# An SSM block with a mixture of experts on eight cores: down projections as plain fp32 matmuls in place of three split products

## The chip, the cores and the metric

One Trainium2 chip; the program runs on 8 of its cores, and no core talks to another. The metric is the device time of one execution in microseconds (us), that of the slowest core. TensorE appears as PE (matmuls) and PEld (its weight loads), VectorE as DVE, ScalarE as ACT, GpSimd as POOL, SyncE as SP.

## The reference

`x` is 4 x 256 x 256 fp32. First a selective state-space block over the context is added to it (its convolution, step sizes, scan over 256 tokens and gate; this change leaves it as it is). Then comes the part that matters here, on the normalized `x` (512 features wide inside, 256 outside):

```python
def _swiglu(x, gw, uw, dw):
    return jax.nn.silu(x @ gw) * (x @ uw) @ dw
shared_out = _swiglu(x, shared_gate_w, shared_up_w, shared_down_w)
probs = jax.nn.softmax(x @ wg.T, axis=-1)
topw, sel = jax.lax.top_k(probs, 2)
...
for e in range(8):
    out = out + _swiglu(x, gate_w[e], up_w[e], down_w[e]) * expert_w[:, e:e + 1]
return out + shared_out
```

## The kernel before, in words

**Split over cores.** A core owns 128 tokens (half a batch row). Every core computes all nine experts (the shared one first) for its own tokens, with the tokens on the 128 partitions. The first half of the program, up to about 59 us of the profile, is the state-space block. The second half is the expert part, in which `i` counts the experts.

**Matrices.** Every expert has three matrices of 128 x 1024 fp32 (512 KB): gate, up, down, 27 in all. `ORDER`, from `use_order`, fixes one order for all engines: gate and up of expert i, then down of expert i-2. `n` is a matrix's place in it. SP loads them in that order (L306) into a ring of `RAW` = 8 raw buffers: five of their own (`w_raw`), three in the space of `diag_a`, which the state-space block uses first. From the ninth on, a load waits for the subtraction that frees its buffer.

**Split products.** A matmul of fp32r operands goes through TensorE once, with reduced precision. So each matrix is split: ACT copies it to fp32r (`split_hi`, L559, `w_hi`), and POOL (`split_lo`, L755) or DVE (L808) computes the rest, `w_raw - w_hi`, into `w_lo`. `ON_VECTOR` names the places whose rest DVE computes: 11 of 27; POOL has 16. Nine pairs (`SPLIT`) form a ring. The input of gate and up is split likewise once (`xc_hi`, `xc_lo`), and a projection (`project`, L504) is three products of two 128x512 matmuls each, into one bank of PSUM.

**One expert's path.** ACT makes the tanh of the gate (L681; its tile is named `drive`). DVE multiplies it with the gate (L1070, "gated") and with the up projection and the token's routing weight (L1078, "hid"; its tile is named `decay_win`). TensorE transposes hid in four pieces (`turn`, L516). ACT copies the transpose to fp32r (L691, `hid_hi`) and DVE takes the rest (L1084, `hid_lo`). `down` (L533) is three products of four 128x256 matmuls, adding to one PSUM tile over all experts. TensorE goes through `project` gate, `project` up, `turn(i-1)`, `down(i-2)` for every i: one step below is one such round. L1094 adds the sum to the residual, and SP stores it.

**Routing.** Top-2 weights are a chain of small DVE instructions on 128x8 or 128x1 tiles (`routes`, L1034 to L1061). DVE runs it in pieces between the first experts' work: L1034 and L1035, then after gated(0) L1039 and L1041, then after gated(1) all from L1045 to L1061. hid(1) needs its result; hid(0), of the shared expert, doesn't.

**What sets the order.** Every engine runs its own list in order; semaphores link them. ACT makes six `w_hi` ahead of the expert part (`BEFORE`), then up to three for every i, one ahead of and two behind the copy of the transposed hid. POOL runs its subtractions in one loop after the state-space work. DVE takes its own at the end of iteration i while their place is under `BEFORE + SPLIT_AHEAD + KINDS * i`.

Of the kernel before, what the change touches and what calls it, by code (L numbers as in the profile page):

```python
# [92 lines left out]
def build(nc, xz, xo, params, dt_w, weights, out):  # L105
    with ExitStack() as stack:
# [179 lines left out]
        def lo_ready(n):

            if n in ON_VECTOR:
                return lo_vector, sum(m in ON_VECTOR for m in range(n + 1))
            return lo_pool, sum(m not in ON_VECTOR for m in range(n + 1))  # L290
# [21 lines left out]
        def _(pe):  # L312
# [206 lines left out]
            def down(i):  # L519

                n = PLACE[i, DOWN]
                s = n % SPLIT
# [4 lines left out]
                for a, (h, w) in enumerate(todo):
                    if w is w_lo:
                        pe.wait_ge(*lo_ready(n))
                    if h is hid_lo:  # L530
                        pe.wait_ge(hid_lo_done, i + 1)
                    for c in range(IC):
# [618 lines left out]
```

## Time and profile before

| what | us |
|---|---|
| kernel time, median of 3 runs | 117.58 (116.6 to 118.12) |
| profiled execution, span of its slowest core (core 1) | 115.6 |
| spans of all eight cores | 109.8 to 115.6 |
| span of core 6 | 114.2 |
| mean busy time of core 1: PE / DVE / POOL / ACT | 91.4 / 97.0 / 74.5 / 63.6 |

The span runs from the first to the last instruction of a core. The profiled execution has no time of its own beside it; the kernel time is taken in other executions and also holds what lies around the span. The profile is that of core 1 unless another is named.

### The profile page before, as it was taken

How to read it: one execution, taken by the hardware profiler on the slowest of the kernel's cores; microseconds unless marked ns; L12 is line 12 of the kernel's file. 1: busy time of each engine (PE TensorE's matmuls, PEld its weight loads, DVE VectorE, ACT ScalarE, POOL GpSimd, SP SyncE). 2: the span in 40 equal slices, each digit the busy share in tenths (PEclk: the TensorE clock that was granted, in tenths of full speed). 3: DMA queues.
4: the chain of work that ended last, by engine and by line, in shares of the span. 5: the costliest groups of instructions: out<-in, count | busy, mean ns of one | idle time of the engine just before them, and what ended most of it. 6: DMA issues, size and time to landing. Idle time of an engine off the chain costs nothing.

```text
span 115.6 us, 1414 instructions; the slowest of 8 cores (109.8 to 115.6 us)
## 1 busy us (share of the span) xinstructions
PE 91.4 (79%) x449; PEld 69.4 (60%) x449; DVE 97.0 (84%) x134; ACT 63.6 (55%) x114; POOL 74.5 (64%) x58
## 2 busy tenths in 40 slices
PE   5399779899179996845169999947999999982990
PEld 2044425466076986732048778817897988952990
DVE  0079999999999999999994999999999934999521
ACT  4059483899904995000045778973597449950220
POOL 4028897078279999999930526895756918999000
PEclk9999995999855587799555799996899999998599
DMA  2998910000000490055000079956889998100001
GB/s 69 200 278 286 343 47 0 0 0 9 3 0 0 146 393 9 0 181 181 0 0 0 0 248 330 346 170 251 205 271 289 244 349 336 57 0 0 0 3 45
DMA packets 4761, 15.29 MB, mean 132 GB/s; under 512 B 521, under 2 KB 1170, under 8 KB 4754
## 3 DMA queue, kind: packets, MB, share of 16 engines
q1 hardware_dynamic: 4482, 14.94, 39.2%
q10 hardware_dynamic: 272, 0.26, 1.1%
q8 instruction: 3, 0.05, 0.2%
q14 instruction: 4, 0.03, 0.1%
HBM read 15.07 MB, written 0.13 MB: 131 GB/s over the span
## 4 chain that ended last, share of the span: by engine, by line
DVE 57%; issue 14%; DMA 13%; PE 10%; ACT 2%; DVEq 0%; ACTq 0%
DVE w_lo L808 12%; DVE drive L926 11%; DMA diag_a<-weights 9%; PE bank L533 5%; DMA par<-params 4%; DVE xc L995 4%; DVE drive L1070 3%; PE bank L504 2%; DVE hid_lo L1084 2%; DVE part L934 2%; DVE conv L831 2%; DVE decay_win L1078 2%; DVE drive L906 2%; DVE u L838 2%; DVE xo_sum L989 2%
## 5 line engine op out<-in xcount | busy, mean ns | idle before, releaser
L755 POOL TENSOR_TENSOR w_lo<-w_raw,w_hi 128x1024 fp32r<-128x1024 f32 x10 | 29.0, 2918 | 6.4 <-ACT w_hi L559 6.4
L755 POOL TENSOR_TENSOR w_lo<-diag_a,w_hi 128x1024 fp32r<-128x1024 f32 x6 | 15.5, 2579 | 11.0 <-ACT w_hi L559 11.0
L559 ACT CAST w_hi<-w_raw 128x1024 fp32r<-128x1024 f32 x18 | 18.4, 1047 | 1.0 <-DMA w_raw<-weights 1.0
L808 DVE TENSOR_TENSOR w_lo<-w_raw,w_hi 128x1024 fp32r<-128x1024 f32 x8 | 15.1, 1910 | 0.0
L504 PE MATMUL bank<-w_lo,xc_hi 128*128 128x512 f32 x36 | 12.0, 416 | 1.5 <-DVE w_lo L808 1.5
L764 POOL TENSOR_TENSOR handed<-fade,du_t 128x512 f32<-128x512 f32 x6 | 10.1, 1686 | 4.7 <-ACT du_t L660 3.5
L504 PE MATMUL bank<-w_hi,xc_hi 128*128 128x512 f32 x36 | 12.8, 436 | 0.0
L926 DVE TENSOR_TENSOR_SCAN drive<-decay,drive 128x516 f32<-128x516 f32 x6 | 12.8, 2168 | 0.0
L316 PE MATMUL bank<-filler 128*128 128x512 bf16 (+2 forms) x31 | 10.4, 471 | 2.8 <-POOL filler L699 1.3
L504 PE MATMUL bank<-w_hi,xc_lo 128*128 128x512 f32 x36 | 12.2, 421 | 0.0
L409 PE MATMUL bank<-par,part 128*128 128x128 f32 x44 | 9.2, 379 | 3.5 <-DVE part L934 2.8
L559 ACT CAST w_hi<-diag_a 128x1024 fp32r<-128x1024 f32 x9 | 9.3, 1046 | 3.3 <-DMA diag_a<-weights 3.3
L409 PEld LDWEIGHTS bank<-par,part 128*128 128x128 f32 x44 | 8.2, 282 | 4.0 <-DVE part L934 3.2
L691 ACT CAST hid_hi<-bank 128x512 fp32r<-128x512 f32 x9 | 5.3, 588 | 9.7 <-PE bank L516 9.7
L393 PEld LDWEIGHTS bank<-b_before,handed 128*128 128x128 f32 x48 | 7.7, 242 | 4.6 <-issue 4.0
L393 PE MATMUL bank<-b_before,handed 128*128 128x1 f32 x48 | 7.5, 280 | 3.3 <-DVE drive L914 3.3
L504 PEld LDWEIGHTS bank<-w_lo,xc_hi 128*128 128x128 f32 x36 | 7.2, 203 | 3.6 <-DVE w_lo L808 2.0
L1070 DVE SCALAR_TENSOR_TENSOR drive<-drive,bank 128x512 f32<-128x512 f32 x9 | 6.1, 678 | 3.4 <-ACT drive L681 3.4
L516 PE MATMUL bank<-par,decay_win 128*128 128x128 f32 x36 | 6.5, 310 | 3.0 <-DVE decay_win L1078 3.0
L504 PEld LDWEIGHTS bank<-w_hi,xc_lo 128*128 128x128 f32 x36 | 7.3, 203 | 1.8
L668 ACT CAST xc_hi<-bank 128x128 fp32r<-128x128 f32 x2 | 0.5, 266 | 14.2 <-PE bank L481 14.2
L681 ACT ACTIVATE drive<-bank,half_scale 128x512 f32<-128x512 f32 x9 | 6.2, 689 | 3.8 <-PE bank L504 3.8
(135 smaller groups left out, 202.2 us busy)
## 6 DMA issues: line engine op xcount, KB each, us to landing
w_raw<-weights SPq DMA_DIRECT2D x18, 512.0 KB, 7.2
diag_a<-weights SPq DMA_DIRECT2D x9, 512.0 KB, 8.2
par<-params SPq DMA_DIRECT2D x1, 262.5 KB, 4.9
xz_sb<-xz ACTq DMA_DIRECT2D x1, 256.0 KB, 5.7
par<-params SPq DMA_DIRECT2D x1, 237.5 KB, 6.2
xo_sb<-xo SPq DMA_DIRECT2D x1, 128.0 KB, 5.5
out<-result SPq DMA_DIRECT2D x1, 128.0 KB, 1.7
dtw<-dt_w SPq DMA_DIRECT2D x1, 9.0 KB
```

What stands on the lines that cost most here:

```text
L316: nc.tensor.matmul(bank_of[:, 0:cols], filler[:, 0:P], filler[:, 0:cols], start=True, stop=True)
L393: mm = nc.tensor.matmul(ps_handed[:, j * NG + n:j * NG + n + 1], handed[j % 2][:, n, :], b_before[:, (g + 1) * NG + n:(g + 1) * NG + n + 1 ...
L409: mm = nc.tensor.matmul(ps_y[k][:, 0:P], part[g % 2][:, k, n, :], ident, start=False, stop=((g, k) in SUM_ORDER[-KH:] and n == terms - 1), ...
L504: mm = nc.tensor.matmul(out_bank[:, :], x[:, k, :], w[s][:, k * I:(k + 1) * I], start=(t == 0), stop=(t == len(todo) - 1))
L516: mm = nc.tensor.transpose(ps_hid[i % 2][:, c * P:(c + 1) * P], hid[i % 2][:, c * P:(c + 1) * P], ident)
L559: nc.scalar.copy(w_hi[n % SPLIT][:, :], w_raw[n % RAW]).then_inc(w_hi_done, 1)
L681: nc.scalar.activation(tanh_g[i % 2], ps_gate[i % 2][:, :], ACT.Tanh, scale=half_scale[:, :]).then_inc(tanh_done, 1)
L755: nc.gpsimd.tensor_tensor(w_lo[n % SPLIT][:, :], w_raw[n % RAW], w_hi[n % SPLIT][:, :].bitcast(F32), ALU.subtract).then_inc(lo_pool, 1)
L764: nc.gpsimd.tensor_tensor(handed[j % 2][:, :, :], fade[j % 2][:, :, :], du_t[:, k * P:(k + 1) * P].unsqueeze(1).to_broadcast([P, NG, P]), ...
L808: nc.vector.tensor_tensor(w_lo[n % SPLIT][:, :], w_raw[n % RAW], w_hi[n % SPLIT][:, :].bitcast(F32), ALU.subtract).then_inc(lo_vector, 1)
L926: nc.vector.tensor_tensor_scan(both, decay[g][:, k, :, :].rearrange("p n t -> p (n t)"), both, 0.0, ALU.mult, ALU.add).then_inc(scan_done, 1)
L1070: nc.vector.scalar_tensor_tensor(out=gated[i % 2], in0=tanh_g[i % 2], scalar=1.0, in1=ps_gate[i % 2][:, :], op0=ALU.add, op1=ALU.mult).the ...
```

## The change

The nine down matrices leave the split scheme. SP loads each into one of four buffers of its own (`w_whole`), and from the fifth on the load waits for the down projection four experts back. `down` is four plain fp32 matmuls of 128x256 straight from that buffer, with the transposed hid copied to fp32 by ACT (`hid_t`). DVE's `hid_lo` goes, and nine of 27 copies to `w_hi` and subtractions to `w_lo` go. The 18 gate and up matrices keep theirs; `j` counts them (`TURN`), the raw ring of eight and the ring of pairs, now seven, run over j. DVE has 5 of the 18 subtractions (j in 2, 7, 10, 13, 16), POOL 13.

```diff
-SPLIT = 9
+SPLIT = 7
...
-ON_VECTOR = {n for n in range(MATS) if n in (2, 7) or 8 <= n < MATS - 1 and n % 2 == 0}
+SPLITS = [n for n, (_, m) in enumerate(ORDER) if m != DOWN]
+TURN = {n: j for j, n in enumerate(SPLITS)}
+WHOLE = 4
+ON_VECTOR = {2, 7, 10, 13, 16}
...
             for n, (i, m) in enumerate(ORDER):
 
-                if n == RAW_OWN:
+                if m == DOWN:
+                    if i >= WHOLE:
+                        sp.wait_ge(mat_used, PLACE[i - WHOLE, DOWN] + 1)
+                    sp.dma_start(w_whole[i % WHOLE][:, :], weights[EXPERTS[i], m]).then_inc(whole_in[i % WHOLE], 16)
+                    continue
+                j = TURN[n]
+                if j == RAW_OWN:
                     sp.wait_ge(afade_done, SUMMED * KH)
-                if n >= RAW:
-                    sp.wait_ge(*lo_ready(n - RAW))
-                sp.dma_start(w_raw[n % RAW], weights[EXPERTS[i], m]).then_inc(w_in[n % RAW], 16)
+                if j >= RAW:
+                    sp.wait_ge(*lo_ready(j - RAW))
+                sp.dma_start(w_raw[j % RAW], weights[EXPERTS[i], m]).then_inc(w_in[j % RAW], 16)
...
             def down(i):
 
-                n = PLACE[i, DOWN]
-                s = n % SPLIT
-                pe.wait_ge(w_hi_done, n + 1)
-                pe.wait_ge(hid_hi_done, i + 1)
-                low_terms = [(hid_hi, w_lo), (hid_lo, w_hi)]
-                todo = [(hid_hi, w_hi)] + (low_terms if i else low_terms[::-1])
-                for a, (h, w) in enumerate(todo):
...
+                pe.wait_ge(whole_in[i % WHOLE], 16 * (i // WHOLE + 1))
+                pe.wait_ge(hid_t_done, i + 1)
+                for c in range(IC):
+                    mm = nc.tensor.matmul(ps_out[:, 0:H], hid_t[i % 2][:, c, :], w_whole[i % WHOLE][:, c * H:(c + 1) * H],
...
-                    if split < min(MATS, BEFORE + ROUND_AHEAD + KINDS * i):
+                    if split < min(len(SPLITS), BEFORE + ROUND_AHEAD + 2 * i):
...
-            for n in range(MATS):
-                if n not in ON_VECTOR:
-                    split_lo(n)
+            for j in range(len(SPLITS)):
+                if j not in ON_VECTOR:
+                    split_lo(j)
...
-                if i >= 1:
-                    dve.wait_ge(hid_hi_done, i)
-                    if i >= 3:
-                        dve.wait_ge(mat_used, PLACE[i - 3, DOWN] + 1)
-                    nc.vector.tensor_tensor(hid_lo[(i - 1) % 2][:, :, :],
...
-                    while split and split[0] < BEFORE + SPLIT_AHEAD + KINDS * i:
+                    while split and split[0] < BEFORE + SPLIT_AHEAD + 2 * i:
```

The changed file's line numbers are lower by 2 to 12 for the same code: the two subtractions are L743 on POOL and L796 on DVE there, gated is L1058, hid L1066.

**POOL, its subtractions around the first experts.** `w_raw0`, `w_raw1` and so on are the raw buffers, `w_hi` and `w_lo` the pairs. Before, behind the sixth subtraction of its list (matrix n = 6) come those of n = 9, 11, 13:

```order
L755 TENSOR_TENSOR w_lo5<-diag_a,w_hi5 128x1024
L755 TENSOR_TENSOR w_lo6<-diag_a,w_hi6 128x1024
L755 TENSOR_TENSOR w_lo0<-w_raw1,w_hi0 128x1024
L755 TENSOR_TENSOR w_lo2<-w_raw3,w_hi2 128x1024
L755 TENSOR_TENSOR w_lo4<-diag_a,w_hi4 128x1024
L755 TENSOR_TENSOR w_lo6<-diag_a,w_hi6 128x1024
L755 TENSOR_TENSOR w_lo8<-w_raw1,w_hi8 128x1024
```

and now, behind that of j = 6, those of j = 8, 9, 11:

```order
L743 TENSOR_TENSOR w_lo5<-diag_a,w_hi5 128x1024
L743 TENSOR_TENSOR w_lo6<-diag_a,w_hi6 128x1024
L743 TENSOR_TENSOR w_lo1<-w_raw0,w_hi1 128x1024
L743 TENSOR_TENSOR w_lo2<-w_raw1,w_hi2 128x1024
L743 TENSOR_TENSOR w_lo4<-w_raw3,w_hi4 128x1024
L743 TENSOR_TENSOR w_lo5<-w_raw4,w_hi5 128x1024
L743 TENSOR_TENSOR w_lo0<-diag_a,w_hi0 128x1024
```

Behind n = 6 the places 7 and 8 were DVE's, so that POOL's next was n = 9. Now only j = 7 is DVE's there, and POOL's next are j = 8 and j = 9, two in a row. In ACT's list the copies of j = 8 and 9 stand where those of n = 8 and 9 stood: behind the tanh of expert 1, one ahead of the copy of the transposed hid(0) and one behind it.

**DVE, from the last routing instruction on.** Before, after the routing weights (`wts`) and hid(1), came the rest of the transposed hid and two subtractions:

```order
L1061 SCALAR_TENSOR_TENSOR wts<-both,small,prob 128x8
L1078 SCALAR_TENSOR_TENSOR decay_win<-drive0,wts,bank5 128x512
L1084 TENSOR_TENSOR hid_lo0<-bank6,hid_hi0 128x512
L808 TENSOR_TENSOR w_lo7<-diag_a,w_hi7 128x1024
L808 TENSOR_TENSOR w_lo8<-w_raw0,w_hi8 128x1024
L1070 SCALAR_TENSOR_TENSOR drive0<-drive0,bank0 128x512
L1078 SCALAR_TENSOR_TENSOR decay_win<-drive0,wts,bank4 128x512
L1084 TENSOR_TENSOR hid_lo1<-bank7,hid_hi1 128x512
L808 TENSOR_TENSOR w_lo1<-w_raw2,w_hi1 128x1024
L808 TENSOR_TENSOR w_lo3<-w_raw4,w_hi3 128x1024
```

and now one subtraction (j = 7) and then the next gated:

```order
L1049 SCALAR_TENSOR_TENSOR wts<-both,small,prob 128x8
L1066 SCALAR_TENSOR_TENSOR decay_win<-drive0,wts,bank5 128x512
L796 TENSOR_TENSOR w_lo0<-diag_a,w_hi0 128x1024
L1058 SCALAR_TENSOR_TENSOR drive0<-drive0,bank0 128x512
L1066 SCALAR_TENSOR_TENSOR decay_win<-drive0,wts,bank4 128x512
L796 TENSOR_TENSOR w_lo3<-w_raw2,w_hi3 128x1024
L1058 SCALAR_TENSOR_TENSOR drive0<-drive0,bank1 128x512
L1066 SCALAR_TENSOR_TENSOR decay_win<-drive0,wts,bank5 128x512
L1058 SCALAR_TENSOR_TENSOR drive0<-drive0,bank0 128x512
L1066 SCALAR_TENSOR_TENSOR decay_win<-drive0,wts,bank4 128x512
```

The `hid_lo` rows are gone, and one subtraction stands where there were two. The routing instructions ahead of these rows stand in the same order as before.

## Rows read from the trace of the kernel before

**Rows 1.** Windows, 82 to 92 us: busy us and instructions by engine, clock, DMA.
```profile
82.00:92.00 10.00, 10.00 (x62) 8.73 (x61) 9.89 (x12) 6.64 (x9) 7.54 (x3) 1.00 0.92 248
```

**Rows 2.** Timeline, PE, two neighbouring turns: start us, us, line, tiles, shapes.
```profile
84.97 0.60 PE L516 MATMUL bank<-par,decay_win 128*128 128x128 f32 x4
...
89.62 0.60 PE L516 MATMUL bank<-par,decay_win 128*128 128x128 f32 x4
```

**Rows 3.** Timeline, PE, the last two products of one down.
```profile
90.53 0.64 PE L533 MATMUL bank<-w_lo,hid_hi 128*128 128x256 f32 x4
...
91.00 0.64 PE L533 MATMUL bank<-w_hi,hid_lo 128*128 128x256 f32 x4
```

**Rows 4.** Timeline, PE, plain fp32 matmuls and what follows them.
```profile
12.76 0.70 PE L337 MATMUL bank<-u,par 128*128 128x256 f32 x2 [0.48 <-DVE u L838]
...
13.30 0.52 PE L340 MATMUL bank<-par,u 128*128 128x16 f32 x4
...
22.57 1.10 PE L382 MATMUL bank<-diag_a,after 128*128 128x512 f32 x2
...
23.50 0.39 PE L358 MATMUL bank<-rows,sel 128*128 128x128 bf16 x4
...
50.07 1.16 PE L409 MATMUL bank<-par,part 128*128 128x128 f32 x8 [1.49 <-DVE part L934]
```

**Rows 5.** Timeline, PE: waits in brackets; turns; the result.
```profile
77.40 0.74 PE L504 MATMUL bank<-w_lo,xc_hi 128*128 128x512 f32 x2 [1.53 <-DVE w_lo L808]
...
78.78 1.11 PE L516 MATMUL bank<-par,decay_win 128*128 128x128 f32 x4 [0.64 <-DVE decay_win L1078]
...
106.11 1.11 PE L516 MATMUL bank<-par,decay_win 128*128 128x128 f32 x4 [2.37 <-DVE decay_win L1078]
...
109.51 0.60 PE L516 MATMUL bank<-par,decay_win 128*128 128x128 f32 x4
...
113.06 0.42 DVE L1094 TENSOR_TENSOR result<-bank,x 128x256 f32<-128x256 f32 x1 [1.60 <-PE bank L533]
```

**Rows 6.** Timeline, DVE while POOL subtracts.
```profile
45.08 11.30 POOL L755 TENSOR_TENSOR w_lo<-w_raw,w_hi 128x1024 fp32r<-128x1024 f32 x4
...
52.11 1.98 DVE L989 TENSOR_TENSOR xo_sum<-xo_sum,y_sum 128x1 f32<-128x1 f32 x1
...
54.33 0.21 DVE L992 TENSOR_SCALAR mean<-y_sum,xo_sum 128x1 f32<-128x1 f32 x1
...
64.76 2.40 POOL L755 TENSOR_TENSOR w_lo<-diag_a,w_hi 128x1024 fp32r<-128x1024 f32 x1 [6.04 <-ACT w_hi L559]
...
65.15 2.03 DVE L1039 SCALAR_TENSOR_TENSOR pick<-shifted,par 128x8 f32<-128x8 f32 x1
```

**Rows 7.** Page, groups: busy us, mean ns of one; DVE's subtractions from w_raw.
```profile
L808 DVE TENSOR_TENSOR w_lo<-w_raw,w_hi 128x1024 fp32r<-128x1024 f32 x8 | 15.1, 1910 | 0.0
```

**Rows 8.** Timeline, DVE, second half of the routing and the product behind it.
```profile
68.68 0.22 DVE L1045 SCALAR_TENSOR_TENSOR rest<-par,small,prob 128x8 f32<-128x8 f32 x1
...
69.33 0.21 DVE L1050 SCALAR_TENSOR_TENSOR pick<-rest,small,par 128x8 f32<-128x8 f32 x1
...
69.98 0.22 DVE L1058 SCALAR_TENSOR_TENSOR both<-par,small,one 128x8 f32<-128x8 f32 x1
...
70.50 0.75 DVE L1078 SCALAR_TENSOR_TENSOR decay_win<-drive,wts,bank 128x512 f32<-128x512 f32 x1
```

**Rows 9.** Timeline of core 6, the same place: ACT, DVE and the turn behind it.
```profile
69.04 1.04 ACT L559 CAST w_hi<-w_raw 128x1024 fp32r<-128x1024 f32 x1
...
69.78 0.22 DVE L1045 SCALAR_TENSOR_TENSOR rest<-par,small,prob 128x8 f32<-128x8 f32 x1
...
70.78 1.05 ACT L559 CAST w_hi<-w_raw 128x1024 fp32r<-128x1024 f32 x1
...
71.61 0.75 DVE L1078 SCALAR_TENSOR_TENSOR decay_win<-drive,wts,bank 128x512 f32<-128x512 f32 x1
...
72.88 0.60 PE L516 MATMUL bank<-par,decay_win 128*128 128x128 f32 x4
```

More of the change, by code:

```diff
@@ L117, in build @@
         xo_sb = sb("xo_sb", [P, H])
+        w_whole = [sb(f"w_whole{i}", [P, MAT]) for i in range(WHOLE)]
         w_hi = [sb(f"w_hi{i}", [P, MAT], F32R) for i in range(SPLIT)]
@@ L215, in build @@
         hid = [flat(decay[0], i) for i in range(2)]
-        hid_hi = [sb(f"hid_hi{i}", [P, IC, P], F32R) for i in range(2)]
-        hid_lo = [sb(f"hid_lo{i}", [P, IC, P], F32R) for i in range(2)]
+        hid_t = [sb(f"hid_t{i}", [P, IC, P]) for i in range(2)]
         result = sb("result", [P, H])
@@ L244, in build @@
         w_in = [sem(f"w_in{i}") for i in range(RAW)]
+        whole_in = [sem(f"whole_in{i}") for i in range(WHOLE)]
         out_stored = sem("out_stored")
@@ L282, in build, with lo_ready @@
         tanh_done, gated_done, hid_done = sem("tanh_done"), sem("gated_done"), sem("hid_done")
-        hidt_done, hid_hi_done, hid_lo_done = sem("hidt_done"), sem("hid_hi_done"), sem("hid_lo_done")
+        hidt_done, hid_t_done = sem("hidt_done"), sem("hid_t_done")
         result_done = sem("result_done")
[L286 to L290, printed above, removed]
+        def lo_ready(j):
+            if j in ON_VECTOR:
+                return lo_vector, sum(m in ON_VECTOR for m in range(j + 1))
+            return lo_pool, sum(m not in ON_VECTOR for m in range(j + 1))
         block = stack.enter_context(nc.Block())
@@ L519, in down @@
             def down(i):
-                n = PLACE[i, DOWN]
-                s = n % SPLIT
-                pe.wait_ge(w_hi_done, n + 1)
-                pe.wait_ge(hid_hi_done, i + 1)
-                low_terms = [(hid_hi, w_lo), (hid_lo, w_hi)]
-                todo = [(hid_hi, w_hi)] + (low_terms if i else low_terms[::-1])
-                for a, (h, w) in enumerate(todo):
[L528 to L532, printed above, removed]
-                        mm = nc.tensor.matmul(ps_out[:, 0:H], h[i % 2][:, c, :], w[s][:, c * H:(c + 1) * H],
-                                              start=(i == 0 and a == 0 and c == 0),
-                                              stop=(i == STEPS - 1 and a == len(todo) - 1 and c == IC - 1),
-                                              skip_group_check=True)
+                pe.wait_ge(whole_in[i % WHOLE], 16 * (i // WHOLE + 1))
+                pe.wait_ge(hid_t_done, i + 1)
+                for c in range(IC):
+                    mm = nc.tensor.matmul(ps_out[:, 0:H], hid_t[i % 2][:, c, :], w_whole[i % WHOLE][:, c * H:(c + 1) * H],
+                                          start=(i == 0 and c == 0), stop=(i == STEPS - 1 and c == IC - 1),
+                                          skip_group_check=True)
                 mm.then_inc(mat_used, 1)
@@ L690, in _ @@
                             act.wait_ge(mat_used, PLACE[i - 3, DOWN] + 1)
-                        nc.scalar.copy(hid_hi[(i - 1) % 2][:, :, :],
-                                       ps_hid[(i - 1) % 2][:, :].rearrange("p (c t) -> p c t", c=IC)).then_inc(hid_hi_done, 1)
-                    if split < min(MATS, BEFORE + ROUND_AHEAD + KINDS * i):
+                        nc.scalar.copy(hid_t[(i - 1) % 2][:, :, :],
+                                       ps_hid[(i - 1) % 2][:, :].rearrange("p (c t) -> p c t", c=IC)).then_inc(hid_t_done, 1)
+                    if split < min(len(SPLITS), BEFORE + ROUND_AHEAD + 2 * i):
                         split_hi(split)
@@ L1024, in _ @@
             dve.wait_ge(post_link, 4)
-            split = [n for n in range(MATS) if n in ON_VECTOR]
+            split = sorted(ON_VECTOR)
             def route(ins):
```

8 lines of the change are left out of this document (3 added, 5 removed).

## The prediction

> **What bounds the kernel now.** I looked first at the windows of the expert part. In a quiet stretch TensorE is busy all the time at the full granted clock, 1.00 or 2.4 GHz, and DVE nearly so [rows 1]. Two neighbouring turns lie 89.62 - 84.97 = 4.65 us apart [rows 2]: that is a step, and TensorE sets it. Then I read the timeline for places where TensorE isn't busy. On core 1 there are two groups [rows 5]. At 77.40 the up projection of expert 3 has waited 1.53 us for a subtraction on DVE, and the turn behind it 0.64 us for hid. At 106.11 a turn has waited 2.37 us. After each the clock is low for a while: turn to turn is 84.97 - 78.78 = 6.19 us in place of 4.65, a loss of 1.5 us [rows 2, 5].
>
> Why does DVE come late? POOL and DVE stand in each other's way. While POOL ran four subtractions from 45.08 to 56.38, a DVE addition of one element per partition took 1.98 us, from 52.11 to 54.09. At 65.15 L1039, on 8 elements, took 2.03 us and ended at 67.18, when POOL's subtraction ended (64.76 + 2.40 = 67.16) [rows 6]. Its like, L1045, L1050 and L1058, take 0.22 us while POOL is idle [rows 8]. All of these read two SBUF tiles. So a DVE instruction with two SBUF inputs that comes while POOL subtracts waits until that subtraction ends. L1070 and L1078 read PSUM for one input and don't show it.
>
> **The change, part by part.** *PE, the products of down.* Before, a product of four 128x256 matmuls takes 91.00 - 90.53 = 0.47 us, and there are three: 1.41 us [rows 3]. Now there are four plain fp32 matmuls. The trace has no four in a row of this shape. The nearest is 128x512: 23.50 - 22.57 = 0.93 us from its start to the next work, so 0.465 us for half the columns, 1.86 us for a down. From above, a single 128x256, its exposed weight load included, takes 13.30 - 12.76 = 0.54 us: 2.16 us. From below, eight instructions of 128 columns took 1.16 us; if twice the columns cost no more, a down is 1.16 us, a gain of 0.25 us [rows 4]. I take 1.86, the row nearest in kind: +0.45 us. The step becomes 4.65 + 0.45 = 5.10 us, and nine downs cost 9 x 0.45 = +4.1 us, all of it on the path where TensorE is the bound.
>
> The weight loads speak against this part too. The Trainium skill (TensorE: Matmul & The Clock Gate, Weight-path perf modes — Fast Weight Load (FWL) and DoubleRow) says that the fast weight load is not on for fp32. By the row of the eight instructions, loads and matmuls together take 0.15 us each, less than the 0.23 us of a 256-column one, so the load stays hidden. Were it not, each down would take the upper bound of 2.16 us and the sum below would be 2.7 us longer.
>
> *DVE and POOL, what goes.* DVE loses nine `hid_lo` and six subtractions, POOL three. That removes what was late at 77.40: the up projection of expert 3 needed n = 8, which DVE began after n = 7. It is j = 7 now, the first that DVE does after hid(1). I also expect no late turn like that of 106.11, since DVE has at most one subtraction in an iteration: two products of at most 0.75 us and a subtraction of 1.9 us in the mean, its waits for POOL included [rows 7, 8], make 3.4 us in a step of 5.10. The step is then TensorE's. Gone on core 1: 1.53 + 0.64 + 1.5, and 2.37 plus about 1.5 of low clock, 7.5 us.
>
> *ACT and SP.* ACT has two copies and one `hid_t` in a step, where it had three and one, at 1.05 us a copy; it isn't late. The fp32 copy of the transposed hid is the same instruction in another type. The loads come no later than before: two downs more are issued ahead, and those of experts 4 to 8 wait for the down four experts back, four steps or 20 us ahead of their use. I cost both at nothing; the cover is that lead, and a load or copy that outlasted it would stop TensorE by the rest.
>
> *POOL, what moves.* This is the part that costs. Before, POOL had nothing to do while the second part of the routing ran (L1045 at 68.68 to hid(1) at 70.50 on core 1 [rows 8]): n = 7 and 8 were DVE's, and the copy for n = 9 ended on core 6 at 71.83, when hid(1) had begun [rows 9]. Now j = 8 is POOL's, and its copy to `w_hi` is ready before the routing is done. I work it out on core 6, whose routing is the latest [rows 9]. ACT's copy of place 8 ends at 69.04 + 1.04 = 70.08, and POOL starts at about 70.15. L1045 (69.78) is through. L1050 comes 69.33 - 68.68 = 0.65 us behind L1045 [rows 8], at 70.43, and waits until POOL ends, 70.15 + 2.40 = 72.55. Then POOL, whose copy of place 9 is ready at 71.83, takes the port behind L1050 at 72.76 until 75.16. L1058 comes 0.65 us behind L1050, at 73.20, and waits until 75.16. hid(1) starts 70.50 - 69.98 = 0.52 us behind L1058, at 75.68 in place of 71.61, and ends at 76.43. No third subtraction is ready: ACT copies j = 11 only after the turn. Queued behind hid(1) on DVE are j = 7 and gated(2), for which nobody waits yet; but TensorE's turn(1) waits, and all else of TensorE behind it. It starts at 76.45, not 72.88: +3.6 us of idle TensorE. On the other cores, where the first of the two may catch L1045, the same sum gives 3 to 4 us. Behind such a gap I expect the low clock once, at the 1.5 us of the row above.
>
> A rule that would shift this: the Trainium skill (SBUF — State Buffer, Who interferes with whom) lets a `tensor_scalar` from SBUF to SBUF contend for the port pair that VectorE shares with GpSimd, too: "Whoever issues first gets the shared pair for the whole instruction". L1048 would then be caught before L1050, and hid(1) would come about 0.2 us later. The trace shows L992, such an instruction, at 0.21 us in the middle of POOL's four [rows 6]; I leave it out.
>
> **The sum.** From turn(1) to the end every core does the same, at TensorE's pace. Turn(1) to turn(7): 6 x 5.10 = 30.6 us. Turn(8) to the result took 113.06 - 109.51 = 3.55 us [rows 5], with two downs: 4.45 now. Turn(7) to turn(8) has one down and no projections. At the low clock it took 109.51 - 106.11 = 3.40 us, half of which is 1.70; 3.55 less one down is 2.14. I take 1.95 between them, and 2.4 now. Together 37.5 us. Core 6: 76.45 + 37.5 = 113.95, and with 1.5 of low clock 115.45. From the result's start to the end of the span core 1 shows 115.6 - 113.06 = 2.5 us: the span is 118.0 us, against 115.6 for the slowest core before. The median of the runs is 117.6, 2.0 above that span; the same distance gives **120.0 us**, 2.1% slower.
>
> **The rivals.** *A: the small routing instructions get through, and the change is faster.* For it: TensorE's two gaps go, and L1045 on core 6 is ahead of POOL. Against it: L1039 and L989, both tiny, waited in full. Then turn(1) stays at 72.9, core 6 ends at 72.9 + 37.5 + 2.5 = 112.9, and the time is 114.9, 2.3% faster. *B: one of the two waits only.* If POOL takes j = 9 too late to catch L1058, hid(1) starts at 73.7 and turn(1) at 74.5; with 1.0 of low clock the span is 74.5 + 37.5 + 1.0 + 2.5 = 115.5 and the time 117.5, no change. *C: plain fp32 costs the upper bound, and the clock stays low for twice as long.* Then nine downs add 9 x 0.30 = 2.7 and the clock 1.5: 124.2 us. For it speaks that the gap of 3.6 us is longer than any TensorE had in the expert part; against it, that later products are back to back. *D: DVE becomes the bound,* if each of its three late subtractions waits out a whole one of POOL (2.4 us) on top of the mean. Then 3.4 + 2.4 is 0.7 us over the step, three times: 122 us. *That the change doesn't do what it says* would show as nine products with `w_lo` left in down; the code has none.
>
> **How the numbers follow.** The forecast, both waits and fp32 at 1.86 us, has 0.57: 118.5 to 121.5. A has 0.15, B 0.12, C and D together 0.16. Ten percent below 115.8 and ten above 122.6 are left out, so the range is 115.8 to 122.6. The measurement tells about 2% from no change, so the bounds are 115.2 and 119.9. Faster is most of A: 0.12. The forecast lies just on the upper bound; 0.32 of its 0.57 goes above it, and with C and D slower is 0.48. The rest, 0.40, is within 2%.
>
> **What would show it.** Right: turn(1) waits about 3.6 us for hid(1); two routing instructions last over 1.5 us and end with a subtraction of POOL; turns lie 5.1 us apart from expert 3 on; no wait at the up projection of expert 3; four matmuls of down take 1.8 to 1.9 us. Wrong: routing instructions of 0.22 us beside a running POOL, a step under 4.9 or over 5.3 us, or a late wait of TensorE for hid.

## The result and the profile after

| what | us |
|---|---|
| kernel time after, median of 4 runs | 118.85 (118.0 to 119.14) |
| kernel time before, median of 4 runs beside them | 117.85 (116.6 to 118.15) |
| ratio after to before, with its 95% interval | 1.016 (1.008 to 1.024) |
| profiled execution after: its own time, span of its slowest core (core 7) | 119.14, 117.3 |
| spans of all eight cores | 110.4 to 117.3 |

The changed kernel is slower, by 0.8 to 2.4%; whether it is by more than 2% these runs don't tell. The forecast was 120.0, 2.1% slower. Some executions of every kernel here, before or after, run some per cent slower with a lower granted clock on half of the cores or on all; medians and ranges hold them, ratios leave them out, so that 1.016 isn't 118.85 / 117.85.

From the page after, core 7: section 1, and two of its groups (busy us, mean ns of one, idle before them):

```profile
PE 97.4 (83%) x413; PEld 72.2 (62%) x413; DVE 82.3 (70%) x119; ACT 55.7 (47%) x105; POOL 64.4 (55%) x55
...
L743 POOL TENSOR_TENSOR w_lo<-w_raw,w_hi 128x1024 fp32r<-128x1024 f32 x9 | 23.9, 2667 | 9.3 <-ACT w_hi L547 9.2
L522 PE MATMUL bank<-w_whole,hid_t 128*128 128x256 f32 x72 | 18.6, 408 | 0.0
```

DVE fell from 97.0 us (core 1 before) to 82.3 and POOL from 74.5 to 64.4. TensorE rose from 91.4 to 97.4, but most of that is a low clock that core 7 had for longer (below): core 1 has 92.9 after. Each down is eight instructions now (72 for nine), and none of them waited. DVE's subtractions from `w_raw`, which met POOL less, became shorter: from the grouped view of core 7, the group that answers to [rows 7] (1910 ns there). Its two from `diag_a` did not (2128 ns, before 2047).

```profile
L796 DVE TENSOR_TENSOR w_lo<-w_raw,w_hi 128x1024 fp32r<-128x1024 f32 x3 | 3.9, 1285 | 0.0
```

The view of waits of the same core gives, for the turns (us in total, times, longest):

```profile
PE bank L514 <- DVE decay_win L1066: 3.7, 2, 3.2
```

TensorE's matmuls of the projections (L502) and of the downs (L522) have no line in that view: the stalls at the up projection of expert 3 and at a late turn [rows 5] are gone. One wait of 3.2 us is new; the other of the two is 0.54 us at turn(0). The timeline of core 7 shows what makes it (start us, us, engine, line):

```profile
68.93 4.88 POOL L743 TENSOR_TENSOR w_lo<-w_raw,w_hi 128x1024 fp32r<-128x1024 f32 x2 [0.87 <-ACT w_hi L547]
...
69.59 1.76 DVE L1033 SCALAR_TENSOR_TENSOR rest<-par,small,prob 128x8 f32<-128x8 f32 x1
...
71.58 2.25 DVE L1036 TENSOR_SCALAR one<-par,small 128x8 f32<-128x8 f32 x1
...
73.81 0.21 DVE L1038 SCALAR_TENSOR_TENSOR pick<-rest,small,par 128x8 f32<-128x8 f32 x1
...
74.97 0.75 DVE L1066 SCALAR_TENSOR_TENSOR decay_win<-drive,wts,bank 128x512 f32<-128x512 f32 x1
...
75.78 1.12 PE L514 MATMUL bank<-par,decay_win 128*128 128x128 f32 x4 [3.18 <-DVE decay_win L1066]
...
83.66 0.60 PE L514 MATMUL bank<-par,decay_win 128*128 128x128 f32 x4
...
108.44 0.60 PE L514 MATMUL bank<-par,decay_win 128*128 128x128 f32 x4
...
110.60 0.60 PE L514 MATMUL bank<-par,decay_win 128*128 128x128 f32 x4
...
114.77 0.42 DVE L1075 TENSOR_TENSOR result<-bank,x 128x256 f32<-128x256 f32 x1 [5.33 <-PE bank L522]
```

POOL's subtractions of j = 8 and 9 run from 68.93 to 73.81. The routing instruction L1033, which took 0.22 us as L1045 before [rows 8], comes at 69.59 and ends at 71.35, when the first of the two is through (68.93 + 2.4). L1036 comes 0.2 us behind it, meets the second, and ends at 73.83 with it. L1038, with POOL idle, takes 0.21. hid(1) starts at 74.97 and TensorE's turn(1) at 75.78, after 3.18 us of waiting. On cores 0, 1, 2 and 6 the same two instructions are held. On cores 3, 4 and 5 POOL gets its copies at another moment, and its second subtraction, which starts 0.6 us behind the end of its first, meets another instruction. The timeline of core 4:

```profile
69.62 1.25 DVE L1033 SCALAR_TENSOR_TENSOR rest<-par,small,prob 128x8 f32<-128x8 f32 x1
...
71.09 0.23 DVE L1036 TENSOR_SCALAR one<-par,small 128x8 f32<-128x8 f32 x1
...
71.95 1.91 DVE L1046 SCALAR_TENSOR_TENSOR both<-par,small,one 128x8 f32<-128x8 f32 x1
```

L1033 comes in the middle of POOL's first subtraction (68.46 to 70.84), L1036 while POOL is idle, and L1046, which was L1058 before, after the start of the second one (71.47 to 73.83). Turn(1) waits 2.34 us there. The windows of core 7 from that turn on (columns as in [rows 1]):

```profile
75.78:83.66 7.88, 7.88 (x24) 6.39 (x25) 4.02 (x5) 2.72 (x4) 3.05 (x1) 0.62 0.30 110
83.66:88.63 4.97, 4.97 (x26) 4.17 (x25) 1.45 (x3) 3.17 (x5) 2.37 (x1) 1.00 0.74 213
```

The step behind the wait runs at a mean granted clock of 0.62 and takes 7.88 us; at the full clock a step is 88.63 - 83.66 = 4.97, and 4.95 on the others. So the low clock costs 2.9 us here. On cores 0, 1, 2 and 6 (waits of 3.20 to 3.34 us) that step took 6.37 to 6.54, a loss of 1.5; on cores 3, 4 and 5 (waits of 2.33 to 2.37) it took 5.0, no loss.

**The balance**, between the two profiled executions, core 1 before and core 7 after. Turn(0) and turn(1) of core 1 before:

```profile
68.22 0.66 PE L516 MATMUL bank<-par,decay_win 128*128 128x128 f32 x4
...
71.51 0.60 PE L516 MATMUL bank<-par,decay_win 128*128 128x128 f32 x4
```

From turn(1) to the result core 1 took 113.06 - 71.51 = 41.6 us before [rows 5], and core 7 takes 114.77 - 75.78 = 39.0 after: 2.6 less. Nine downs at +0.30 (the step of 4.95 against 4.65) cost 2.7, and the low clock 2.9. What went are four long steps of core 1, which took 8.2 us more than steps without a stall: the waits of 1.53, 0.64 and 2.37 us and the low clock at and behind them. That is 2.7 + 2.9 - 8.2 = -2.6. Ahead of it, turn(0) to turn(1) grew from 3.3 us to 6.65, which is the held routing, +3.4, and turn(0) itself is 0.9 later on this core (69.13 and 68.22; over the cores it spreads by more than that in either kernel). Together -2.6 + 3.4 + 0.9 = +1.7 us, the difference of the spans of 115.6 and 117.3.

### The profile page after: what moved, and what is told of

Same layout as the page of the kernel before. It is cut to its first block, busy times and chain, and to the rows that moved or that the text cites. A ratio compares the mean times of both kernels' runs of the same rounds, so it can differ in the third digit from the quotient of the medians.

```text
span 117.3 us, 1301 instructions; the slowest of 8 cores (110.4 to 117.3 us)
## 1 busy us (share of the span) xinstructions
PE 97.4 (83%) x413; PEld 72.2 (62%) x413; DVE 82.3 (70%) x119; ACT 55.7 (47%) x105; POOL 64.4 (55%) x55
## 4 chain that ended last, share of the span: by engine, by line
PE 38%; DVE 22%; issue 2%; DVEq 0%
PE bank L502 17%; PE bank L522 15%; DVE drive L914 5%; DVE xc L983 4%; PE bank L514 4%; DVE one L1036 2%; PE bank L407 2%; DVE pick L1027 2%; DVE rest L1033 1%; DVE decay_win L1066 1%; DVE xo_sum L977 1%; DVE part L922 1%; DVE drive L1058 1%; DVE w_lo L796 1%; PE bank L484 1%
## 5 line engine op out<-in xcount | busy, mean ns | idle before, releaser
L743 POOL TENSOR_TENSOR w_lo<-w_raw,w_hi 128x1024 fp32r<-128x1024 f32 x9 | 23.9, 2667 | 9.3 <-ACT w_hi L547 9.2
L522 PE MATMUL bank<-w_whole,hid_t 128*128 128x256 f32 x72 | 18.6, 408 | 0.0
L1058 DVE SCALAR_TENSOR_TENSOR drive<-drive,bank 128x512 f32<-128x512 f32 x9 | 6.2, 685 | 16.9 <-ACT drive L669 16.9
L522 PEld LDWEIGHTS bank<-w_whole,hid_t 128*128 128x128 f32 x72 | 14.2, 206 | 1.8
L743 POOL TENSOR_TENSOR w_lo<-diag_a,w_hi 128x1024 fp32r<-128x1024 f32 x4 | 10.5, 2634 | 8.6 <-ACT w_hi L547 8.6
L502 PE MATMUL bank<-w_hi,xc_hi 128*128 128x512 f32 x36 | 14.5, 484 | 0.0
L547 ACT CAST w_hi<-w_raw 128x1024 fp32r<-128x1024 f32 x12 | 12.1, 1043 | 0.1
L502 PE MATMUL bank<-w_hi,xc_lo 128*128 128x512 f32 x36 | 12.1, 421 | 0.0
L407 PE MATMUL bank<-par,part 128*128 128x128 f32 x44 | 10.9, 437 | 1.1 <-DVE part L922 1.0
L502 PE MATMUL bank<-w_lo,xc_hi 128*128 128x512 f32 x36 | 11.7, 408 | 0.0
L407 PEld LDWEIGHTS bank<-par,part 128*128 128x128 f32 x44 | 9.9, 330 | 1.7 <-DVE part L922 1.6
L679 ACT COPY hid_t<-bank 128x512 f32<-128x512 f32 x9 | 5.3, 586 | 10.5 <-PE bank L514 10.4
L314 PEld LDWEIGHTS bank<-filler 128*128 128x128 bf16 x31 | 3.5, 131 | 9.0 <-DVE conv L819 3.3
L502 PEld LDWEIGHTS bank<-w_hi,xc_lo 128*128 128x128 f32 x36 | 7.5, 208 | 1.9
L502 PEld LDWEIGHTS bank<-w_hi,xc_hi 128*128 128x128 f32 x36 | 7.4, 211 | 1.7 <-ACT xc_hi L656 0.4
```

What stands on the lines that cost most here:

```text
L314: nc.tensor.matmul(bank_of[:, 0:cols], filler[:, 0:P], filler[:, 0:cols], start=True, stop=True)
L407: mm = nc.tensor.matmul(ps_y[k][:, 0:P], part[g % 2][:, k, n, :], ident, start=False, stop=((g, k) in SUM_ORDER[-KH:] and n == terms - 1), ...
L502: mm = nc.tensor.matmul(out_bank[:, :], x[:, k, :], w[s][:, k * I:(k + 1) * I], start=(t == 0), stop=(t == len(todo) - 1))
L522: mm = nc.tensor.matmul(ps_out[:, 0:H], hid_t[i % 2][:, c, :], w_whole[i % WHOLE][:, c * H:(c + 1) * H], start=(i == 0 and c == 0), stop=( ...
L547: nc.scalar.copy(w_hi[n % SPLIT][:, :], w_raw[n % RAW]).then_inc(w_hi_done, 1)
L743: nc.gpsimd.tensor_tensor(w_lo[n % SPLIT][:, :], w_raw[n % RAW], w_hi[n % SPLIT][:, :].bitcast(F32), ALU.subtract).then_inc(lo_pool, 1)
```

## The experiments

The theory: POOL's two subtractions that now fall into the routing hold two small DVE instructions, and that, not fp32, keeps the change from being faster. The rivals: the fp32 downs themselves cost what was gained; or the moved split between DVE and POOL does. All kernels are the changed one with the edit shown, but for the eighth, and none leaves out a part of the reference. In each batch the kernel before was timed on the same chip: 117.29 us for the first four, 116.96 for the next three, 117.37 for the last two.

**1. POOL pauses until hid(1) is done.**

```diff
             for j in range(len(SPLITS)):
+                if j == 8:
+                    pool.wait_ge(hid_done, 2)
                 if j not in ON_VECTOR:
                     split_lo(j)
```

> The changed kernel with one wait more: POOL starts its subtraction of j = 8 only when hid(1) is done. Nothing else moves. Theory (POOL's subtractions of j = 8 and 9 hold the port while DVE does the second part of the routing): the two routing instructions that took 1.8 and 2.2 us fall to about 0.2, turn(1) waits under 0.3 us in place of 2.3 to 3.3, the clock doesn't fall behind it, steps stay at 4.95 us. Time 118.9 - 3 - 1.5 = 114 to 115 us, below the kernel before. Rival 1 (the slower down products cost the time; the gap would only be moved to a later wait, since j = 8 and 9 come 3 us later): time 118 to 119 us. Rival 2 (turn(1) would wait for something else, the copies or loads): turn(1) still waits 2 us or more and names another releaser.

Measured: 112.65 us (112.22 to 113.34), a ratio of 0.964 (0.956 to 0.973) to before and 6.2 us under the changed kernel. The timeline of its slowest core, 4:

```profile
70.10 0.22 DVE L1035 SCALAR_TENSOR_TENSOR rest<-par,small,prob 128x8 f32<-128x8 f32 x1
...
70.56 0.23 DVE L1038 TENSOR_SCALAR one<-par,small 128x8 f32<-128x8 f32 x1
...
71.93 0.75 DVE L1068 SCALAR_TENSOR_TENSOR decay_win<-drive,wts,bank 128x512 f32<-128x512 f32 x1
...
72.76 6.65 POOL L743 TENSOR_TENSOR w_lo<-w_raw,w_hi 128x1024 fp32r<-128x1024 f32 x2 [4.17 <-DVE decay_win L1068]
...
72.92 0.60 PE L514 MATMUL bank<-par,decay_win 128*128 128x128 f32 x4
```

The two held instructions take 0.22 and 0.23 us, turn(1) has no bracket, and the step behind it is 4.95 us at once (the next turn is at 77.87); the granted clock is 1.00 to the end. The same holds of all eight cores. POOL, though it now starts 4.17 us later, makes nobody late. From turn(0) to the end of the span core 7 took 48.2 us after, and core 4 takes 41.9 here: 6.3 less, of which 3.2 are the wait and 2.9 the low clock. So the theory stands: without the hold the change is 3.6% faster (2.7 to 4.4%). The time is below the 114 to 115 us expected, which reckoned with 1.5 us of low clock. On cores with that smaller loss the hold cost 4.7.

**2. DVE takes more places, as it did before.**

```diff
-ON_VECTOR = {2, 7, 10, 13, 16}
+ON_VECTOR = {2, 6, 7, 8, 11, 12, 15, 16}
```

> The changed kernel with each gate and up matrix subtracted on the engine that had it in the kernel before: DVE has j = 2, 6, 7, 8, 11, 12, 15, 16, POOL the other ten. It is the change of down alone, without the moved work. Theory: POOL's next after j = 5 is j = 9, whose copy ends about when the routing ends, so no routing instruction is held over 0.5 us, turn(1) waits under 0.5 us; DVE has two subtractions behind hid(1), the first held by POOL for up to 2.4 us, so turn(2) may wait up to 0.5 us. Time 114 to 115.5 us. Rival 1 (the down products cost the time): 118 us or more. Rival 2 (DVE becomes late again when it has eight subtractions): a wait of 1.5 us or more at a projection or a turn, time 116 to 118.

Measured: 116.17 us (115.8 to 121.63), a ratio of 0.997 (0.991 to 1.003), no change. Of the three cases set out, it is rival 2 that came: a turn waits for DVE. The timeline of core 6, the slowest, and below it one row of core 3:

```profile
68.35 0.22 DVE L1033 SCALAR_TENSOR_TENSOR rest<-par,small,prob 128x8 f32<-128x8 f32 x1
...
70.48 5.73 POOL L743 TENSOR_TENSOR w_lo<-w_raw,w_hi 128x1024 fp32r<-128x1024 f32 x2 [11.64 <-ACT w_hi L547]
...
70.84 3.10 DVE L796 TENSOR_TENSOR w_lo<-diag_a,w_hi 128x1024 fp32r<-128x1024 f32 x1
...
73.87 3.42 DVE L796 TENSOR_TENSOR w_lo<-w_raw,w_hi 128x1024 fp32r<-128x1024 f32 x1
...
78.73 1.00 PE L514 MATMUL bank<-par,decay_win 128*128 128x128 f32 x4 [2.16 <-DVE decay_win L1066]
...
85.43 0.60 PE L514 MATMUL bank<-par,decay_win 128*128 128x128 f32 x4
```

```profile
69.12 2.23 DVE L1049 SCALAR_TENSOR_TENSOR wts<-both,small,prob 128x8 f32<-128x8 f32 x1
```

DVE has two subtractions in a row behind hid(1), beside two of POOL's: 3.10 and 3.42 us where one without POOL takes 1.22. gated(2) and hid(2) are queued behind them, so on six cores turn(1) doesn't wait and turn(2) waits 2.13 to 2.17 us. On cores 3 and 4 POOL's copy is ready earlier: its subtraction, from 68.92 on core 3, catches the last routing instruction, turn(1) waits 2.14 us there, and turn(2) not at all. The step behind the wait is 6.62 to 6.71 us on six cores, about 1.7 of it low clock, and 5.0 on cores 1 and 5. The long wait of turn(2) is the kind of stall that the kernel before had [rows 5]. So the moved split wasn't only a cost: it took this stall away and put the other in its place.

**3. Only the second subtraction pauses** (the same gate at `j == 9`).

> The changed kernel with POOL waiting for hid(1) ahead of j = 9, not of j = 8: one of the two subtractions runs during the routing. Theory: one routing instruction is held for 1.8 us or so, the second not; hid(1) starts 1.8 to 2 us earlier than in the changed kernel measured from the tanh of expert 1, turn(1) waits 0.5 to 1.3 us. Time 115.5 to 117. Rival (one held instruction is hidden or both are the same event): turn(1) waits as in the changed kernel, or not at all.

Measured: 114.2 us, one run. Core 4, the slowest:

```profile
68.93 2.41 POOL L743 TENSOR_TENSOR w_lo<-w_raw,w_hi 128x1024 fp32r<-128x1024 f32 x1 [1.33 <-ACT w_hi L547]
...
69.12 2.24 DVE L1035 SCALAR_TENSOR_TENSOR rest<-par,small,prob 128x8 f32<-128x8 f32 x1
...
71.59 0.23 DVE L1038 TENSOR_SCALAR one<-par,small 128x8 f32<-128x8 f32 x1
...
73.76 0.66 PE L514 MATMUL bank<-par,decay_win 128*128 128x128 f32 x4 [1.66 <-DVE decay_win L1068]
```

One subtraction, one held instruction, both ending at 71.35 (on core 2 the held one is L1038); turn(1) waits 1.12 to 1.66 us over the eight cores, where 0.5 to 1.3 was expected, and the step behind it is 5.0 us on all of them. There is no low clock, and the time is below the 115.5 to 117 us expected.

**4. The comparison's 8 columns as 7 and 1.** Which of the small instructions can be held?

```diff
-                nc.vector.tensor_scalar(one1[:, :], rank, small[:, 1:2], None, ALU.is_equal).then_inc(one1_done, 1)
+                nc.vector.tensor_scalar(one1[:, 0:7], rank[:, 0:7], small[:, 1:2], None, ALU.is_equal)
+                nc.vector.tensor_scalar(one1[:, 7:8], rank[:, 7:8], small[:, 1:2], None, ALU.is_equal).then_inc(one1_done, 1)
```

> The changed kernel with the routing's tensor_scalar on 8 columns from SBUF to SBUF (the second instruction that was held, 2.25 us) written as two, on 7 columns and on 1. Theory A (it is held because with an even number of columns it runs in a mode that reads through both ports): both odd ones take 0.2 to 0.3 us beside POOL's subtraction, and the next instruction with two SBUF inputs (pick2) is held in their place for 1.7 to 2.1 us; turn(1) waits as long as before, time 118 to 119.5. Theory B (any instruction that touches SBUF is held when it comes while POOL has just started): one of the odd ones takes 2 us and pick2 0.2.

Measured: 118.64 us, one run; both theories fell. Core 1, the slowest:

```profile
69.98 4.73 POOL L743 TENSOR_TENSOR w_lo<-w_raw,w_hi 128x1024 fp32r<-128x1024 f32 x2 [1.97 <-ACT w_hi L547]
...
70.06 2.37 DVE L1036 TENSOR_SCALAR one<-par,small 128x7 f32<-128x7 f32 x1
...
72.34 0.20 DVE L1037 TENSOR_SCALAR one<-par,small 128x1 f32<-128x1 f32 x1
72.47 0.13 DVE L1038 TENSOR_SCALAR small<-small 128x1 f32<-128x1 f32 x1
72.53 2.20 DVE L1039 SCALAR_TENSOR_TENSOR pick<-rest,small,par 128x8 f32<-128x8 f32 x1
```

Seven columns are held like eight, here and on cores 4, 6 and 7; on the others the comparison came while POOL was idle. The two `tensor_scalar` of one column, at 0.20 and 0.13 us, come just as POOL's second subtraction starts (72.34), and the next instruction with two SBUF tiles is held for the rest of it. On no core does the one-column comparison come well inside a subtraction, so this run doesn't show by itself that one column passes. [rows 6]'s L992 shows it: it took 0.21 us, 0.3 us into a subtraction with 2.0 to go, and does so on all eight cores before and after. Together they say that L992, a single column, told nothing of the 8-column one. On core 1 the edit makes 3.61 us of waiting in place of 3.20.

**5. A third subtraction of POOL** (of j = 8's tiles, into a tile that nobody reads, ahead of the two). It adds nothing but a third subtraction to POOL's work in the routing.

```diff
+                if j == 8:
+                    pool.wait_ge(w_hi_done, j + 1)
+                    nc.gpsimd.tensor_tensor(spare[:, :], w_raw[j % RAW], w_hi[j % SPLIT][:, :].bitcast(F32), ALU.subtract)
                 if j not in ON_VECTOR:
                     split_lo(j)
```

> The changed kernel with one subtraction more on POOL, ahead of that of j = 8: the same inputs, into a spare tile that nobody reads. It is ready as early as j = 8, so POOL runs three in a row during the routing. Theory: a third instruction of the routing is held for about 2 us, hid(1) starts 2.0 to 2.4 us later than in the changed kernel, turn(1) waits 4.5 to 5.7 us, time 120.5 to 122.5 us. With the run where POOL waits for hid(1) ahead of j = 8 (none held, no wait) and the one where only j = 9 waits (one held, 1.1 to 1.7 us) this makes a row of 0, 1, 2, 3 subtractions. Rival (the wait is not set by the port but by something that happens once): turn(1) waits 2.3 to 3.3 us as in the changed kernel.

Measured: 121.07 us, one run, inside the 120.5 to 122.5 expected. Core 1:

```profile
67.22 2.44 DVE L1037 SCALAR_TENSOR_TENSOR rest<-par,small,prob 128x8 f32<-128x8 f32 x1
...
69.89 2.08 DVE L1040 TENSOR_SCALAR one<-par,small 128x8 f32<-128x8 f32 x1
...
71.95 2.31 DVE L1042 SCALAR_TENSOR_TENSOR pick<-rest,small,par 128x8 f32<-128x8 f32 x1
```

Three subtractions, three held instructions, on all eight cores. Turn(1) waits 4.67 to 5.81 us. With the runs above this makes a ladder: 0, 1, 2 and 3 subtractions in the routing give waits of 0, 1.1 to 1.7, 2.3 to 3.3 and 4.7 to 5.8 us, and times of 112.7, 114.2, 118.9 and 121.1 us. The second and the fourth time are single runs, and the times hold the low clock too, which comes only with two held instructions or more; the waits are the cleaner measure.

**6. The same hold ahead of the experts.** Before the expert part POOL subtracts too, and DVE's chain to the first projection stands in it [rows 6]. Here two pauses of POOL, one until `xc` is made, one until the scale of the tokens is; the pause of the first experiment isn't in it.

```diff
+                if j == 3:
+                    pool.wait_ge(xc_done, KH)
+                if j == 4:
+                    pool.wait_ge(post_link, 4)
```

> The changed kernel with POOL pausing ahead of j = 3 until both halves of xc are done, and ahead of j = 4 until the scale of the normalization is done. The same port should cost time before the experts too: on core 7 of the changed kernel the addition to xo_sum and the two halves of xc take 1.98, 1.9 and 2.4 us beside POOL's subtractions, and are 0.2 to 0.3 us without. Theory: the three fall to 0.2 to 0.4 us, the first projection starts 4.5 to 5.5 us earlier. The pause of j = 6 isn't in this run, so routing instructions are held by j = 5, 6 or 8 as before or worse. Time 113 to 117 us. Rival (the first projection waits for something else, such as w_lo of j = 0 and 1): it starts less than 2 us earlier.

Measured: 115.25 us, one run. The first projection starts at 53.0 to 55.2 us over the cores, where the changed kernel has 56.7 to 60.3. Part of it is lost again behind it: DVE's subtraction of j = 2 now meets POOL, and POOL's j = 6, 8 and 9 fall into the second part of the routing and hold three instructions of it, on core 1 for 0.85, 2.14 and 2.31 us. Core 1:

```profile
56.40 3.11 DVE L800 TENSOR_TENSOR w_lo<-w_raw,w_hi 128x1024 fp32r<-128x1024 f32 x1
...
59.56 0.88 PE L502 MATMUL bank<-w_lo,xc_hi 128*128 128x512 f32 x2 [2.12 <-DVE w_lo L800]
...
70.53 1.11 PE L514 MATMUL bank<-par,decay_win 128*128 128x128 f32 x4 [4.00 <-DVE decay_win L1070]
```

**7. All pauses**: those of experiment 6, and `pool.wait_ge(hid_done, 2)` at `j == 6`.

> The changed kernel with three pauses of POOL: ahead of j = 3 until xc is done, ahead of j = 4 until the normalization's scale is done, and ahead of j = 6 until hid(1) is done. Theory: the start of the experts comes 4.5 to 5.5 us earlier, and no routing instruction of the second part is held. Against the run with the pause of j = 8 alone, 112.7 us, that is 107 to 109 us. What could take some back: w_lo of j = 5 is done 2 to 3 us later than needed by the up projection of expert 2, which would show as a wait there; and the first half of the routing may be held by j = 4 or 5. Rival (POOL's pauses make it late for the projections and cost as much as they give): 112 us or more, with waits at L502 for POOL.

Measured: 109.12 us (109.06 to 112.43), a ratio of 0.935 (0.926 to 0.944). On its slowest core, 2, the sum and the two `xc` ahead of the experts take 0.16 and 0.61 us (L977 and L983 of the changed kernel took 1.51 and 4.28 on core 7), and the longest wait of TensorE left in the expert part is at expert 1:

```profile
52.54 0.16 DVE L983 TENSOR_TENSOR xo_sum<-xo_sum,y_sum 128x1 f32<-128x1 f32 x1
...
54.19 0.61 DVE L989 SCALAR_TENSOR_TENSOR xc<-y_gated,mean,xo_sb 128x128 f32<-128x128 f32 x2
...
61.93 0.74 PE L502 MATMUL bank<-w_lo,xc_hi 128*128 128x512 f32 x2 [1.59 <-DVE w_lo L802]
```

The time is just above the 107 to 109 us expected.

**8. The kernel before, with the same three pauses.** Is it the pauses alone, or is the change worth something beside them?

```diff
             for n in range(MATS):
+                if n == 3:
+                    pool.wait_ge(xc_done, KH)
+                if n == 4:
+                    pool.wait_ge(post_link, 4)
+                if n == 6:
+                    pool.wait_ge(hid_done, 2)
                 if n not in ON_VECTOR:
                     split_lo(n)
```

> The kernel before, down projections split as they were, with the same three pauses of POOL (ahead of the subtractions of n = 3, 4 and 6). It tells what the plain down projections are worth once POOL stays out of the way. Theory: the start of the experts gains the same 4.5 to 5.5 us, but the 27 subtractions then don't fit in the port: POOL's 16 and DVE's 11 need some 51 us of it, and the pauses took over 5 us out. TensorE waits for w_lo several times, 4 us or more in all from expert 3 on. Time 113 to 116 us, against 109.1 for the changed kernel with the same pauses. Rival (the pauses alone make the gain; plain fp32 costs 0.3 us a step and gives nothing): 106 to 109 us, no waits for w_lo after expert 2.

Measured: 113.18 us (112.86 to 113.47), a ratio of 0.962 (0.954 to 0.971). The view of waits of its slowest core, 1:

```profile
PE bank L516 <- DVE decay_win L1084: 4.6, 5, 1.8
...
PE bank L504 <- DVE w_lo L814: 2.9, 2, 1.5
...
PE bank L533 <- POOL w_lo L755: 0.7, 1, 0.7
```

That is eight waits of TensorE in the expert part, the last at 103.5 us; the seventh experiment has two of over 0.5 us there, both at its start. From expert 3 on the waits come to 4.8 us as expected, but only 1.3 of them name a `w_lo`; the rest are turns that wait for hid, which stands behind DVE's subtractions. With equal pauses the change is worth 113.2 - 109.1 = 4.1 us; the two ratios to the kernel before, from different batches, are 0.962 and 0.935 and make it 3.2. Nine downs at +0.30 cost 2.7, and the waits that DVE and POOL no longer cause are more.

**9. The second pause until DVE's first subtraction is through** (`pool.wait_ge(lo_vector, 1)` in place of `post_link`, the rest as in 7), against the 1.59 us left there.

> The changed kernel with the three pauses, the second one now until DVE's subtraction of j = 2 is done, which comes 1.2 us behind the scale. In the run with three pauses that subtraction took 3.1 us beside POOL's j = 4, and TensorE waited 1.6 to 2.1 us for it at the gate of expert 1. Theory: that wait falls under 0.3 us, since the subtraction of j = 2 takes 1.2 us alone; POOL's j = 4 and 5 come 1.2 us later and still ahead of their projections. Time 109.1 - 1.7 = 107 to 108 us. Rival (POOL's j = 4, 5 and 6 become late instead): no change, with the wait at a later projection or at turn(0).

Measured: 107.93 us (107.55 to 109.02), a ratio of 0.921 (0.909 to 0.933), the best kernel of the study. Core 5, the slowest:

```profile
58.27 1.22 DVE L802 TENSOR_TENSOR w_lo<-w_raw,w_hi 128x1024 fp32r<-128x1024 f32 x1
...
59.54 0.73 PE L502 MATMUL bank<-w_lo,xc_hi 128*128 128x512 f32 x2 [0.24 <-DVE w_lo L802]
60.01 2.00 DVE L1033 SCALAR_TENSOR_TENSOR pick<-shifted,par 128x8 f32<-128x8 f32 x1
...
63.04 0.66 PE L514 MATMUL bank<-par,decay_win 128*128 128x128 f32 x4 [1.36 <-DVE decay_win L1072]
```

The subtraction takes 1.22 us, not 3.12, and its wait 0.24. POOL's next one holds `pick`, as it did in the seventh experiment (1.75 us there, and 1.12 at turn(0)), so turn(0) waits 1.36 us. That is the rest of it that no run here took away.

## Why the prediction was right, and where it was off

The forecast of 120.0 us lies 1.0% over the measured 118.85, and the direction and the main mechanism, POOL's two subtractions that hold the routing, are as forecast. Taken apart against the profiled execution of core 7, the terms were: turn(1) at 76.45, measured 75.78 (-0.7, of which 0.4 is a shorter wait and 0.3 an earlier start than the core 6 that I had reckoned with); turn(1) to the result at the full clock 37.5, measured 38.99 - 2.93 = 36.1 (-1.4); low clock 1.5, measured 2.9 (+1.4); the time outside the span 2.0, measured 119.14 - 117.3 = 1.8 (-0.2). The low clock made good for the mis-sized downs, and that was luck; the total is better than its terms.

- **The price of a down, the term that was mis-sized.** I took 1.86 us. The step is 4.95 and not 5.10, so a down is 1.41 + 0.30 = 1.71 us; turn(7) to turn(8), one down and one turn, shows it too, 110.60 - 108.44 = 2.16 in place of 2.4. Nine times 0.15 is the 1.4 us above. In a row the eight instructions take 0.214 us each. My row was one matmul of 128x512 by itself, from its start to the next work [rows 4]: halved and taken four times it counts, as I read it, the single matmul's beginning and end in each; no run tried that apart. Bounds of 1.16 and 2.16 held it.
- **The weight loads** cost nothing that shows: the upper bound of 2.16 us, in which they would, is not reached. They are 72 of 206 ns in the mean, close to the 0.214 us of an instruction. That two instructions of 512 columns take 0.93 us [rows 4], 0.465 each and so twice the 0.214 or a little more, speaks for the columns setting the pace, and not the loads, but no run tells them apart.
- **The hold at the routing** came on all eight cores and was shown by experiments 1, 3 and 5. The wait was 2.3 to 3.3 us, where I had 3.6, and 3 to 4 on other cores. **Which instructions are held was right only in part.** I had L1045 through on core 6, or caught on other cores, then L1050, and L1058 as the last. L1045 (L1033 now) was caught on all eight. The second was L1058 (L1046 now) on cores 3 to 5; on the other five it was the comparison L1048 (L1036 now), 0.2 us behind the first. That is the rule that I had weighed and left out: the Trainium skill (SBUF — State Buffer, Who interferes with whom) lists `tensor_scalar` from SBUF to SBUF among those that can contend, and L1036's 2.25 us agree with it. I had read L992's 0.21 us [rows 6] against it, but that one has a single column, and a comparison of 7 columns is held like one of 8 (experiment 4). One subtraction holds one instruction, whichever comes, so the wait is shorter than forecast mainly by the part of the first subtraction that was over when L1045 came: 0.7 us on core 7, 1.2 on core 4, where I had 0.3.
- **Low clock once, 1.5 us**: it came once, at 1.5 us on four cores, not at all on three and at 2.9 on core 7, which set the time. Rival C's second half (twice as long) came true on that core alone, for a wait no longer than that of the four.
- **No late wait of TensorE, the stall at expert 3 gone, DVE under the step**: right. Windows of one step at the full clock have DVE busy 1.43 to 4.38 of 4.95 us.
- **ACT and SP at nothing**: right; no projection and no down waited for a copy or a load.
- **The rivals.** A, the faster case, needs the hold away: experiment 1 took it away and got 112.65, where A had 114.9 with its 5.10 steps. B, one hold only, is experiment 3: 114.2 against 117.5, which had steps of 5.10 and 1.0 us of low clock that experiment 3 doesn't have. D didn't come, nor did fp32 at its upper bound.

That the slowest core was 7 and not 6 is no step of it: turn(0) starts anywhere from 65.9 to 69.2 us over the cores after, and which core is the slowest differs from run to run. Open stays why the low clock lasts twice as long on core 7 as on core 1, after the same wait.

## What to carry to other kernels

Work that is moved off a full engine lands somewhere in time, not only on an engine: look at which small instructions of another engine it now runs beside, for with two SBUF tiles each of them can last as long as the big instruction beside it. A chain of tiny instructions for which TensorE waits is best left alone: one wait on GpSimd, whose work has slack, bought 6.2 us here, and three of them 10.9. And price a run of matmuls from a run of the same kind, not from a single one with its start and end.

## What the runs showed of the hardware

- A subtraction of POOL on 128x1024 (2.4 us) holds one small DVE instruction (one with two SBUF tiles, or the `tensor_scalar` of the next point), to its own end: 1.25 to 2.44 us in the rows above for what takes 0.22 else, by how far POOL is when it comes. Between two of POOL's the held one gets through, and the next meets POOL's next.
- A `tensor_scalar` from SBUF to SBUF with its scalar from a 128x1 tile is held with 7 or 8 columns (2.37, 2.25 us), not with one (L992, 0.21 us [rows 6]; L1044, 0.21 us, 0.36 us into a subtraction on core 4 after). The Trainium skill (VectorE: DVE Perf Modes, Mode 2×_2P — use both read ports for one tensor) wants the outermost dimension that isn't 1 to be even, or odd and equal for source and destination; 7 and 8 columns both meet that, and a single column, as I read it, has no such dimension. The trace agrees; that this is the reason was not tried by other shapes.
- DVE's and POOL's 128x1024 subtractions side by side stretch: DVE's to 3.10, 3.42 and 3.11 us in the rows above, against 1.22; two of POOL's take 5.73 us beside them in experiment 2 and 6.65 in experiment 1, against 4.88 in the routing.
- The low clock behind a wait of TensorE isn't told by the length of the wait alone. The step behind it had a granted clock of 1.00 and no loss after 1.1 to 1.7 us (experiment 3), after 2.15 and 2.17 (experiment 2, cores 1 and 5), after 2.33 to 2.37 (cores 3 to 5 after) and after 3.0 (experiment 4, cores 0, 3 and 5). It had a mean of 0.75 and lost 1.75 us after 2.16 (experiment 2, core 6), 0.62 and 2.9 after 3.18 (core 7 after). In experiment 5 the same wait, 5.25 and 5.26 us, cost 1.4 us on core 7 (0.78) and 3.0 on core 3 (0.61).
